# A language-model tower on one core: pairs of attention-value products evicted together, signs of the norm shift on GpSimd, residual sums by tile

## The chip, the cores and the metric

The kernel runs on one core of a Trainium2 chip. The metric is the device time of one execution in microseconds (us). An execution was also taken by the hardware profiler, and the rows below come from that one. The engines are named as the profile names them: PE is TensorE (matmul), PEld its weight load, DVE is VectorE, ACT is ScalarE, POOL is GpSimd, SP is SyncE.

## What is computed

128 sequences of 128 tokens go through an embedding lookup (rows of 256 floats) and one layer of two blocks, each with a residual sum.

```
h = table[x]                                             # 128 x 128 x 256
h = h + attention(layernorm(h), 16 heads of 64, band of 64 tokens back, biases)
h = h + ffn(layernorm(h))
    # ffn: a second attention of 16 heads of 16 (softmax over the query axis), then
    # z @ Wo, l2 norm, @ Wff, l2 norm, gelu
```

Products are made in two halves: every float32 operand is split into a high and a low float16, and three products (high x high, high x low, low x high) are summed.

## The kernel before

A *group* is four sequences (T = 4 tiles of 128 tokens); there are 32 groups. The work is a software pipeline written out by hand: an *iteration* has eight *steps* (s = 0 to 7), and the table `AT` gives for each kind of job the step in which its n-th job runs, counted from the group's own start. So in one iteration four neighbouring groups are in flight (`d` = -1, 0, 1, 2). Iterations run from -1 to 33, and those at both ends hold only some of the groups.

The kinds of job that matter here, with their number in a group:

- `xT`, `k`, `q`, `v` (2, 8, 8, 8): transposes of the normed input and the three projections. `k`, `q` and `v` take six matmuls of 512 columns each.
- `sm` (8 *units*, each half the heads of one tile): scores, their maximum (DVE, L678), the exponential (ACT, L547). POOL then masks it twice (L367, L372), rounds it to a high half (L378) and subtracts for the low half (L381, tile `e_lo`, semaphore `e_l`).
- `pv` (16): each unit's product with the values, in two jobs of four heads (g = 0, 1). A job writes 4 x 66 columns to one bank. Column 64 of each head is the row sum.
- `o` (8): four transposes of the unit's divided result `o_f`.
- `wo` (4): output projection of a tile. DVE adds the residual tile `res1` (L628) and takes the statistics of the second norm.
- `x2T`, `qk2`, `v2`, `z`, `wf` (4 each) and `s2` (8): the second block.

**Banks.** All these jobs but the scores share a ring of four PSUM banks (`RG`). A job's bank is its number in the steady order, modulo 4 (`BANK`). The function `before_on_bank` finds the job that had the bank last, and PE waits until that one's result has been taken out (`done`). One iteration holds 74 jobs, so the count does not close at its end: from one iteration to the next the distance between two users of a bank is 2 for `x2T` 0 and `k` 4 in step 0, and 6 for two others, where it is 4 elsewhere.

**Order.** Every engine runs its own list step by step. PE's step is: `for_max` of the unit (scores for the maximum, L815 and L820), the jobs of the first part (`FIRST`: `x2T`, `k`, `wo` in even steps, `qk2`, `k`, `xT`, `wf` in odd ones), the scores again (L842), the second block's scores (L856), the maxima subtracted (L828), the jobs of the second part (`SECOND`: `z` or `v2`, `pv` twice, `q`, `v`, `o`), and `less_max2` (L864). DVE's function `rest` takes the low halves out of the banks. For `pv` it runs once a job: a reciprocal of four row sums (L617), a wait for it, and a product that writes half of `o_f` (L619). In step 1, between its two parts, stands `first_norm`, which takes the statistics of the next group (L644 to L651).

**Norm shifts.** The normed value is x * rstd + shift with shift = -mean * rstd. DVE multiplies the mean by -1 (L636 and L650) before it adds the epsilon; POOL raises to the power -0.5 (L396, L401) and multiplies (L398, L404); ACT applies it (L519, L532).

**POOL's list** in a step: mask and split of the unit before, then the gather of a new group's rows (step 0, four indirect DMAs at L390), the first norm's part (step 1), the second norm's part (steps of `wo`), the l2 norms (step 3), the gather of the residual rows (step 4, four indirect DMAs at L430), and in step 5 the output sum `y` (L437) and one add of the constant row to all four residual tiles (L440).

Of the kernel before, what the change touches and what calls it, by code (L numbers as in the profile page):

```python
# [8 lines left out]
ALU = mybir.AluOpType  # L9
# [10 lines left out]
def tower_kernel(nc, tok, table, wq, bq, wk, bk, wv, bv, wo, bo, wq2, wk2, wv2, wo2, wff, out):  # L20
# [27 lines left out]
          "pv": [w + 1 for w in range(W) for _ in range(2)],  # L48
          "o": [w + 1 for w in range(W)],
          "wo": [6 + 2 * t for t in range(T)],  # L50
          "x2T": [8 + 2 * t for t in range(T)],
# [26 lines left out]

    STEADY = [job for s in range(STEPS) for part in range(2) for job in jobs(s, SPAN, part)]
    BANK = {(kind, n): p % 4 for p, (kind, _, n) in enumerate(STEADY)}  # L80
    LOOP = (3, NG - 1)

# [13 lines left out]
    with ctx:  # L96
# [3 lines left out]
        def sem(name):  # L100
            return ctx.enter_context(nc.semaphore(name))
# [143 lines left out]

        made = {kind: sem(f"made_{kind}") for kind in AT if kind not in ("sm", "s2")}
        high = {kind: sem(f"high_{kind}") for kind in ("x2T", "qk2", "k", "q", "v", "o", "z", "xT")}
# [15 lines left out]
        def count(it, per, d, n):  # L263

            return it * per + (n - d * per)
# [62 lines left out]
        def _(pool):  # L328
# [31 lines left out]
            def iteration(it, live):  # L360
                for s in range(STEPS):
# [31 lines left out]
                    if s == 1 and -1 in live:  # L393

                        pool.wait_ge(ln1_eps, count(it, 1, -1, 1))
                        nc.gpsimd.tensor_tensor(rstd[:, 0, :], rstd[:, 0, :], pow_half[:], ALU.pow).then_inc(ln1_rs, 1)  # L396
                        pool.wait_ge(ln1_rs, count(it, 1, -1, 1))
                        nc.gpsimd.tensor_tensor(shift[:, 0, :], mv[:, 0, :, 0], rstd[:, 0, :], ALU.mult).then_inc(ln1_sh, 1)  # L398
                    for d, t in at("wo", s, live):
                        pool.wait_ge(ln2_eps, count(it, T, d, t + 1))  # L400
                        nc.gpsimd.tensor_tensor(rstd[:, 1, t:t + 1], rstd[:, 1, t:t + 1], pow_half[:, 0:1],  # L401
                                                ALU.pow).then_inc(ln2_rs, 1)
                        pool.wait_ge(ln2_rs, count(it, T, d, t + 1))
                        nc.gpsimd.tensor_tensor(shift[:, 1, t:t + 1], mv[:, 1, t, 0:1], rstd[:, 1, t:t + 1],  # L404
                                                ALU.mult).then_inc(ln2_sh, 1)
                    if s == 3 and 2 in live:
# [26 lines left out]
                    if s == 5 and 2 in live:  # L433
# [3 lines left out]
                        nc.gpsimd.tensor_tensor(y[:], y[:], h3[:], ALU.add).then_inc(out_sum, 1)  # L437
                    if s == 5 and 0 in live:
                        pool.wait_ge(gathered2, count(it, 16 * T, 0, 16 * T))
                        nc.gpsimd.tensor_tensor(res1[:], res1[:], c_all[:].unsqueeze(1).broadcast_to([P, T, D]),  # L440
                                                ALU.add).then_inc(res1_ok, 1)

# [117 lines left out]
        def _(dve):  # L560
# [17 lines left out]
            dve.wait_ge(consts, 7)  # L578

            def rest(it, kind, d, n):  # L580

# [33 lines left out]
                elif kind == "pv":  # L615
                    pv = b[:, 0:4 * VW].rearrange("p (g d) -> p g d", d=VW)
                    nc.vector.reciprocal(rsum[:, n % 2], pv[:, :, HD]).then_inc(o_r, 1)  # L617
                    dve.wait_ge(o_r, count(it, 2 * W, d, n + 1))
                    nc.vector.tensor_tensor(o_f[:, n % 2], pv[:, :, 0:HD],  # L619
                                            rsum[:, n % 2].unsqueeze(2).broadcast_to([P, 4, HD]),  # L620
                                            ALU.mult).then_inc(done[kind], 1)
                elif kind == "wo":
                    if n == 0:
                        dve.wait_ge(res1_ok, count(it, 1, d, 1))
                        ge(dve, h3_in, count(it, 16, d, 0))
# [9 lines left out]
                    dve.wait_ge(ln2_mv, count(it, T, d, n + 1))  # L635
                    nc.vector.tensor_scalar(mv[:, 1, n, 0:1], mv[:, 1, n, 0:1], -1.0, None, ALU.mult)  # L636
                    nc.vector.tensor_scalar(rstd[:, 1, n:n + 1], mv[:, 1, n, 1:2], LN_EPS, None,  # L637
                                            ALU.add).then_inc(ln2_eps, 1)

            def first_norm(it):  # L640
                dve.wait_ge(gathered, count(it, 16 * T, -1, 16 * T))
                ge(dve, xn_ok, count(it, T, -1, 0))
                for t in range(T):
                    nc.vector.bn_stats(st6[:, 0, t], rows[:, t]).then_inc(ln1_st, 1)  # L644
                dve.wait_ge(ln1_st, count(it, T, -1, T))
                dve.sem_inc(dve_past, 1)
                for t in range(T):
                    nc.vector.bn_aggr(mv[:, 0, t], st6[:, 0, t]).then_inc(ln1_mv, 1)
                dve.wait_ge(ln1_mv, count(it, T, -1, T))
                nc.vector.tensor_scalar(mv[:, 0, :, 0], mv[:, 0, :, 0], -1.0, None, ALU.mult)  # L650
                nc.vector.tensor_scalar(rstd[:, 0], mv[:, 0, :, 1], LN_EPS, None, ALU.add).then_inc(ln1_eps, 1)  # L651
# [274 lines left out]
```

## Time and profile before

| | |
|---|---|
| median of 3 runs | 3072.68 us (3070.48 to 3076.77) |
| the profiled execution | 3075.16 us, of which the span from first to last instruction is 3073.4 us |
| PE busy | 2920.9 us (95%) |
| PEld busy | 1872.8 us (61%) |
| DVE busy | 2386.8 us (78%), 4621 instructions |
| ACT busy | 1815.7 us (59%) |
| POOL busy | 1895.2 us (62%), 1913 instructions |
| granted TensorE clock, mean | 0.989 of full speed |

A matmul's record runs from its start to its modelled end, so that neighbouring matmuls overlap: those of 512 columns last 0.38 us each and follow each other every 0.21 or 0.22 us. An idle stretch of PE in the trace is therefore shorter than the delay of the next start: a delay of up to some 0.17 us does not show as idle at all. Delays are better read from the starts of the same sequence of rows at two places.

### The profile page before, as it was taken

The numbers are of one execution on the slowest core, as the hardware profiler recorded it, in microseconds if no ns is written. First come the engines' busy times: TensorE is split into PE (matmuls) and PEld (weight loads), VectorE is DVE, ScalarE is ACT, GpSimd is POOL, SyncE is SP. The second block draws the span as 40 slices with busy tenths as digits, with TensorE's granted clock in tenths as the row PEclk, the third lists the DMA queues.
The fourth block names the chain that finished last, engine by engine and source line by source line (L and its number), as shares of the span: only waits on it lengthen the run. The fifth ranks groups of instructions, "written<-read, shape, count | busy, mean of one in ns | idle before, by whom it ended". The sixth has DMA issues, their size and how long they took to land. (4 is left out here: it accounts for less than half of the span.)

```text
span 3073.4 us, 90311 instructions
## 1 busy us (share of the span) xinstructions
PE 2920.9 (95%) x37582; PEld 1872.8 (61%) x37582; DVE 2386.8 (78%) x4621; ACT 1815.7 (59%) x3340; POOL 1895.2 (62%) x1913
## 2 busy tenths in 40 slices
PE   3999999999999999999999999999999999999985
PEld 1566666666666666666666666666666666666652
DVE  3678888788888788778788888778787887887774
ACT  2456655666655666655666655666665666665644
POOL 2666666666666666566666666666666666656651
PEclk8999999999999999999999999999999999999997
DMA  2021122212212212212221222221212222212212
GB/s 86 15 43 50 36 50 50 53 47 50 40 46 50 56 46 47 43 43 50 57 45 48 43 43 50 57 48 45 44 42 50 57 50 43 46 39 50 50 43 49
DMA packets 315992, 145.68 MB, mean 47 GB/s; under 512 B 283841, under 2 KB 302530, under 8 KB 315586
## 3 DMA queue, kind: packets, MB, share of 16 engines
q1 hardware_dynamic: 303298, 106.34, 16.4%
q0 software_dynamic: 12288, 33.57, 3.8%
q8 instruction: 299, 4.90, 0.7%
q14 instruction: 107, 0.88, 0.1%
HBM read 39.20 MB, written 16.78 MB: 18 GB/s over the span
## 5 line engine op out<-in xcount | busy, mean ns | idle before, releaser
L381 POOL TENSOR_TENSOR e_lo<-e_f,e_hi 128x1024 f16<-128x1024 f32 x256 | 545.0, 2129 | 21.9
L547 ACT ACTIVATE e_f<-scores 128x1024 f32<-128x1024 f32 x256 | 262.7, 1026 | 284.4 <-PE scores L828 270.2
L367 POOL TENSOR_SCALAR_AFFINE_SELECT e_f<-e_f 128x1024 f32<-128x1024 f32 x256 | 281.5, 1100 | 199.9 <-ACT e_f L547 199.2
L478 ACT ACTIVATE q_hi<-ring,bias_qk 128x512 f16<-128x512 f32 x256 | 175.9, 687 | 385.9 <-PE ring L712 385.9
L712 PE MATMUL ring<-xT_hi,w_hi 128*128 128x512 f16 x1024 | 389.6, 380 | 7.2 <-DVE oT_lo L609 5.0
L712 PE MATMUL ring<-xT_lo,w_hi 128*128 128x512 f16 x1024 | 389.1, 380 | 0.0
L712 PE MATMUL ring<-xT_hi,w_lo 128*128 128x512 f16 x1024 | 388.9, 380 | 0.0
L656 DVE TENSOR_REDUCE sum<-f 128x8 f32<-128x1024 f32 x256 | 309.3, 1208 | 4.8 <-ACT f L512 4.8
L693 DVE TENSOR_REDUCE neg_max<-scores 128x8 bf16<-128x1024 f32 x256 | 310.9, 1214 | 2.4 <-PE scores L856 2.0
L678 DVE TENSOR_REDUCE neg_max<-scores 128x8 bf16<-128x1024 f32 x256 | 310.7, 1214 | 1.0 <-PE scores L820 1.0
L599 DVE SCALAR_TENSOR_TENSOR q_lo<-ring,bias_qk,q_hi 128x512 f16<-128x512 f32 x256 | 191.6, 748 | 149.6 <-ACT q_hi L478 149.4
L378 POOL CAST e_hi<-e_f 128x1024 f16<-128x1024 f32 x256 | 265.3, 1036 | 50.7 <-POOL e_f L372 50.7
L712 PE MATMUL ring<-wo_hi,oT_lo 128*128 128x256 f16 x1024 | 279.1, 273 | 0.0
L712 PE MATMUL ring<-wo_hi,oT_hi 128*128 128x256 f16 x1024 | 279.1, 273 | 0.0
L712 PE MATMUL ring<-wo_lo,oT_hi 128*128 128x256 f16 x1024 | 279.1, 273 | 0.0
L401 POOL TENSOR_TENSOR rstd<-rstd,pow_half 128x1 f32<-128x1 f32 x128 | 71.7, 560 | 323.8 <-DVE rstd L637 323.8
L599 DVE SCALAR_TENSOR_TENSOR k_lo<-ring,bias_qk,k_hi 128x512 f16<-128x512 f32 x256 | 192.2, 751 | 100.8 <-ACT k_hi L478 100.4
L512 ACT ACTIVATE f<-scores 128x1024 f32<-128x1024 f32 x256 | 263.2, 1028 | 11.0 <-PE scores L864 5.5
L478 ACT ACTIVATE k_hi<-ring,bias_qk 128x512 f16<-128x512 f32 x256 | 175.9, 687 | 153.3 <-PE ring L712 153.3
L604 DVE TENSOR_TENSOR v_lo<-ring,v_hi 128x512 f16<-128x512 f32 x256 | 176.5, 690 | 102.1 <-ACT v_hi L481 102.1
L712 PE MATMUL ring<-v_hi,e_hi 128*128 128x66 f16 x2048 | 216.7, 195 | 32.9 <-issue 32.7
L481 ACT ACTIVATE v_hi<-ring 128x512 f16<-128x512 f32 x256 | 152.8, 597 | 155.4 <-PE ring L712 155.4
(151 smaller groups left out, 8619.6 us busy)
## 6 DMA issues: line engine op xcount, KB each, us to landing
h<-h SPq DMA_DIRECT2D x32, 512.0 KB, 3.5
out_dram<-y SPq DMA_DIRECT2D x32, 512.0 KB, 2.8
rows<-in_L_tok_weight_dram,idx POOLq DMA_INDIRECT x128
res<-in_L_tok_weight_dram,idx POOLq DMA_INDIRECT x128, 2.8
qk2T<-qk SPq DMA_TRANSPOSE x128, 4.3
q_hi<-in_L_attn_Wq_dram SPq DMA_DIRECT2D x1, 1024.0 KB
q_lo<-in_L_attn_Wk_dram SPq DMA_DIRECT2D x1, 1024.0 KB
k_hi<-in_L_attn_Wv_dram SPq DMA_DIRECT2D x1, 1024.0 KB
```

Source lines behind the costliest of these rows:

```text
L367: nc.gpsimd.affine_select(out=ef, in_=ef, compare_op=ALU.is_ge, fill=0.0, base=0, pattern=[[0, 2 * C4], [1, P]], channel_multiplier=-1).th ...
L378: nc.gpsimd.tensor_copy(e_hi[:, w % 2].rearrange("p b c n -> p (b c n)"), e_f[:, w % 2].rearrange("p b c n -> p (b c n)")).then_inc(e_h, 1)
L381: nc.gpsimd.tensor_tensor(e_lo[:, w % 2].rearrange("p b c n -> p (b c n)"), e_f[:, w % 2].rearrange("p b c n -> p (b c n)"), e_hi[:, w % 2 ...
L478: nc.scalar.activation(hi[:, n], b, ACT.Identity, bias=bias_qk[:, w, n:n + 1]).then_inc(high[kind], 1)
L512: nc.scalar.activation(f[:, t % 2, c].rearrange("p (b m) n -> p b (m n)", b=2), EF[:], ACT.Exp, scale=SCALE2).then_inc(f_exp, 2)
L547: nc.scalar.activation(e_f[:, w % 2].rearrange("p b c n -> p b (c n)"), AB[:], ACT.Exp, scale=SCALE1).then_inc(e_exp, 1)
L599: nc.vector.scalar_tensor_tensor(out=lo[:, n], in0=b, scalar=bias_qk[:, w, n:n + 1], in1=hi[:, n], op0=ALU.add, op1=ALU.subtract).then_inc ...
L604: nc.vector.tensor_tensor(v_lo[:, t, hs, 0:HD], b.rearrange("p (h d) -> p h d", d=HD), v_hi[:, t, hs, 0:HD], ALU.subtract).then_inc(done[k ...
L656: nc.vector.tensor_reduce(out=sum2[:, t % 2, c * 8:(c + 1) * 8], in_=f[:, t % 2, c], op=ALU.add, axis=AX.X).then_inc(f_sum, 1)
L678: nc.vector.tensor_reduce(out=neg_max[:, w % 2], in_=AB[:].rearrange("p b (c n) -> p b c n", c=C4), op=ALU.max, axis=AX.X, negate=True).th ...
L693: nc.vector.tensor_reduce(out=neg_max2[:, v % 2], in_=EF[:].rearrange("p b (c n) -> p b c n", c=4), op=ALU.max, axis=AX.X, negate=True).th ...
L712: ins = MM(dst, x, w, start=n == 0, stop=n == 3 * len(a) - 1, skip_group_check=True)
```

## The change

- **Pairs.** DVE's `rest` does nothing for the first `pv` job of a unit. After the second it takes one reciprocal of 8 row sums and one product of 8 heads x 64 columns out of two neighbouring banks, and raises `done["pv"]` by 2.
- **Banks.** So that a unit's two `pv` jobs have neighbouring banks, `BANK` is now filled by a walk over the steady order: a `pv` pair takes the neighbouring pair whose later last use is longest ago, every other job the bank used longest ago. The walk moves nine bank waits of an iteration to another job, in steps 0, 5 and 6.
- **Signs.** DVE's two multiplications by -1 are gone. POOL's product becomes a two-step op (mean times rstd from a per-partition operand, times -1). For the first norm it is four instructions of one column in place of one of four columns.
- **Residual sums.** The add of the constant row runs on one tile of 256 columns in each of the steps 5, 6, 7 and 0 (`res1` in `AT`), behind the other work of POOL's step. DVE waits for each tile's own sum.

```diff
+          "res1": [5 + t for t in range(T)],
...
-    BANK = {(kind, n): p % 4 for p, (kind, _, n) in enumerate(STEADY)}
+    BANK, used = {}, [0, 1, 2, 3]
+    for p, (kind, _, n) in enumerate(STEADY):
+        if kind == "pv" and n % 2 == 1:
+            b = BANK[kind, n - 1] + 1
+        elif kind == "pv":
+            b = min(range(3), key=lambda x: max(used[x:x + 2]))
+        else:
+            b = used.index(min(used))
+        BANK[kind, n], used[b] = b, p + 4
...
-                        nc.gpsimd.tensor_tensor(shift[:, 0, :], mv[:, 0, :, 0], rstd[:, 0, :], ALU.mult).then_inc(ln1_sh, 1)
+                        for t in range(T):
+                            sh = nc.gpsimd.tensor_scalar(shift[:, 0, t:t + 1], mv[:, 0, t, 0:1], rstd[:, 0, t:t + 1],
+                                                         -1.0, ALU.mult, ALU.mult)
+                        sh.then_inc(ln1_sh, 1)
...
-                        nc.gpsimd.tensor_tensor(shift[:, 1, t:t + 1], mv[:, 1, t, 0:1], rstd[:, 1, t:t + 1],
-                                                ALU.mult).then_inc(ln2_sh, 1)
+                        nc.gpsimd.tensor_scalar(shift[:, 1, t:t + 1], mv[:, 1, t, 0:1], rstd[:, 1, t:t + 1], -1.0,
+                                                ALU.mult, ALU.mult).then_inc(ln2_sh, 1)
...
-                    if s == 5 and 0 in live:
-                        pool.wait_ge(gathered2, count(it, 16 * T, 0, 16 * T))
-                        nc.gpsimd.tensor_tensor(res1[:], res1[:], c_all[:].unsqueeze(1).broadcast_to([P, T, D]),
-                                                ALU.add).then_inc(res1_ok, 1)
+                    for d, t in at("res1", s, live):
+                        pool.wait_ge(gathered2, count(it, 16 * T, d, 16 * T))
+                        nc.gpsimd.tensor_tensor(res1[:, t], res1[:, t], c_all[:], ALU.add).then_inc(res1_ok, 1)
...
+            def pair(w):
+
+                return RG[:, BANK["pv", 2 * w]:BANK["pv", 2 * w] + 2]
...
                 elif kind == "pv":
-                    pv = b[:, 0:4 * VW].rearrange("p (g d) -> p g d", d=VW)
-                    nc.vector.reciprocal(rsum[:, n % 2], pv[:, :, HD]).then_inc(o_r, 1)
-                    dve.wait_ge(o_r, count(it, 2 * W, d, n + 1))
-                    nc.vector.tensor_tensor(o_f[:, n % 2], pv[:, :, 0:HD],
-                                            rsum[:, n % 2].unsqueeze(2).broadcast_to([P, 4, HD]),
-                                            ALU.mult).then_inc(done[kind], 1)
+                    if n % 2 == 0:
+                        return
+                    pv = pair(n // 2)[:, :, 0:4 * VW].rearrange("p b (g d) -> p b g d", d=VW)
+                    nc.vector.reciprocal(rsum[:], pv[:, :, :, HD]).then_inc(o_r, 1)
+                    dve.wait_ge(o_r, count(it, W, d, n // 2 + 1))
+                    nc.vector.tensor_tensor(o_f[:], pv[:, :, :, 0:HD], rsum[:].unsqueeze(3).broadcast_to([P, 2, 4, HD]),
+                                            ALU.mult).then_inc(done[kind], 2)
                 elif kind == "wo":
+                    dve.wait_ge(res1_ok, count(it, T, d, n + 1))
                     if n == 0:
-                        dve.wait_ge(res1_ok, count(it, 1, d, 1))
...
-                    nc.vector.tensor_scalar(mv[:, 1, n, 0:1], mv[:, 1, n, 0:1], -1.0, None, ALU.mult)
...
-                nc.vector.tensor_scalar(mv[:, 0, :, 0], mv[:, 0, :, 0], -1.0, None, ALU.mult)
```

PE's list in step 0 of an iteration: the transposes of the `x2T` job, then the first matmul of `k` 4, then the first of `wo` 1, with the semaphores that each waits for. Before:

```order
L784 MATMUL ring<-ident,x 128x128 [waits x2_ok,done_v]
L784 MATMUL ring<-ident,x 128x128
L712 MATMUL ring<-xT_hi,w_hi 128x512 [waits done_o]
L712 MATMUL ring<-xT_lo,w_hi 128x512
L712 MATMUL ring<-xT_hi,w_lo 128x512
...
L712 MATMUL ring<-wo_hi,oT_hi 128x256 [waits done_o,done_pv]
```

With the change:

```order
L799 MATMUL ring<-ident,x 128x128 [waits x2_ok,done_q]
L799 MATMUL ring<-ident,x 128x128
L727 MATMUL ring<-xT_hi,w_hi 128x512 [waits done_v]
L727 MATMUL ring<-xT_lo,w_hi 128x512
L727 MATMUL ring<-xT_hi,w_lo 128x512
...
L727 MATMUL ring<-wo_hi,oT_hi 128x256 [waits done_o]
```

The bank waits have moved by one job: `x2T` 0 waits for the last `q` in place of the last `v`, `k` 4 for the last `v` in place of the last `o`, and `wo` 1 for the last `o`.

DVE's list in step 1, from the first norm to the low half of `q` (`rstd` takes the variance plus epsilon, `neg_max` is the second block's maximum). Before:

```order
L650 TENSOR_SCALAR mv<-mv 128x4
L651 TENSOR_SCALAR rstd<-mv 128x4
L693 TENSOR_REDUCE neg_max<-scores 128x8
L617 RECIPROCAL rsum<-ring 128x4
L619 TENSOR_TENSOR o_f<-ring,rsum 128x256
L617 RECIPROCAL rsum<-ring 128x4
L619 TENSOR_TENSOR o_f<-ring,rsum 128x256
L599 SCALAR_TENSOR_TENSOR q_lo<-ring,bias_qk,q_hi 128x512
```

With the change:

```order
L666 TENSOR_SCALAR rstd<-mv 128x4
L708 TENSOR_REDUCE neg_max<-scores 128x8
L635 RECIPROCAL rsum<-ring 128x8
L637 TENSOR_TENSOR o_f<-ring,rsum 128x512
L615 SCALAR_TENSOR_TENSOR q_lo<-ring,bias_qk,q_hi 128x512
```

Eight instructions have become five.

## Rows read from the trace of the kernel before

**Rows 1.** One iteration, all engines: window and its us, busy of each engine, clock, DMA share, GB/s

```profile
1516.00:1607.70 91.70, 90.19 (x1178) 58.09 (x1177) 73.97 (x145) 56.30 (x104) 58.97 (x60) 1.00 0.22 48
```

**Rows 2.** Waits of PE over the span: us in total, times, longest us

```profile
PE ring L776 <- DVE o_f L619: 22.1, 34, 2.1
...
PE ring L712 <- DVE oT_lo L609: 5.0, 31, 0.2
```

**Rows 3.** Timeline of PE, steps 0 and 2: start, us, line, op [idle before, releaser]

```profile
1517.34 0.39 PE L820 MATMUL scores<-k_hi,q_hi 64*128 64x128 f16 x8
...
1518.32 0.39 PE L712 MATMUL ring<-xT_hi,w_hi 128*128 128x512 f16 x1 [0.16 <-DVE oT_lo L609]
...
1540.57 0.39 PE L820 MATMUL scores<-k_hi,q_hi 64*128 64x128 f16 x8
...
1541.16 0.38 PE L712 MATMUL ring<-xT_hi,w_hi 128*128 128x512 f16 x1
```

**Rows 4.** Timeline of DVE around the end of step 7

```profile
1516.97 0.69 DVE L604 TENSOR_TENSOR v_lo<-ring,v_hi 128x512 f16<-128x512 f32 x1 [0.45 <-ACT v_hi L481]
1517.58 0.68 DVE L609 TENSOR_TENSOR oT_lo<-ring,oT_hi 128x512 f16<-128x512 f32 x1
```

**Rows 5.** Timeline of PE, from a `v` job to the `o` job, steps 7 and 1

```profile
1515.93 0.38 PE L712 MATMUL ring<-w_hi,xT_lo 128*128 128x512 f16 x1
1516.14 0.60 PE L776 MATMUL ring<-ident,o_f 128*128 128x128 f32 x4
...
1538.52 0.38 PE L712 MATMUL ring<-w_hi,xT_lo 128*128 128x512 f16 x1
1539.35 0.63 PE L776 MATMUL ring<-ident,o_f 128*128 128x128 f32 x4 [0.45 <-DVE o_f L619]
```

**Rows 6.** Timeline of DVE, step 1

```profile
1532.99 0.75 DVE L599 SCALAR_TENSOR_TENSOR k_lo<-ring,bias_qk,k_hi 128x512 f16<-128x512 f32 x1 [0.21 <-ACT k_hi L478]
...
1536.74 0.17 DVE L650 TENSOR_SCALAR mv<-mv 128x4 f32<-128x4 f32 x1
1536.82 0.16 DVE L651 TENSOR_SCALAR rstd<-mv 128x4 f32<-128x4 f32 x1
...
1538.03 0.17 DVE L617 RECIPROCAL rsum<-ring 128x4 f32<-128x4 f32 x1
...
1538.57 0.17 DVE L617 RECIPROCAL rsum<-ring 128x4 f32<-128x4 f32 x1
```

**Rows 7.** Groups of DVE by shape: count, busy us, mean ns, idle before

```profile
L619 DVE TENSOR_TENSOR o_f<-ring,rsum 128x256 f32<-128x256 f32 x512 | 217.1, 424 | 17.6
...
L604 DVE TENSOR_TENSOR v_lo<-ring,v_hi 128x512 f16<-128x512 f32 x256 | 176.5, 690 | 102.1 <-ACT v_hi L481 102.1
```

**Rows 8.** Timelines of POOL and PE, steps 4 and 5

```profile
1580.14 2.13 POOL L381 TENSOR_TENSOR e_lo<-e_f,e_hi 128x1024 f16<-128x1024 f32 x1
...
1582.37 0.19 PE L712 MATMUL ring<-v_hi,e_hi 128*128 128x66 f16 x1 [0.90 <-issue]
```

**Rows 9.** Groups of POOL by shape: residual sum, power, product, scalar op

```profile
L440 POOL TENSOR_TENSOR res<-res,c_all 128x1024 f32<-128x1024 f32 x32 | 75.4, 2355 | 0.0
...
L396 POOL TENSOR_TENSOR rstd<-rstd,pow_half 128x4 f32<-128x4 f32 x32 | 32.9, 1029 | 190.2 <-DVE rstd L651 190.2
L404 POOL TENSOR_TENSOR shift<-mv,rstd 128x1 f32<-128x1 f32 x128 | 24.2, 189 | 10.0
L409 POOL TENSOR_SCALAR inv<-ss 128x4 f32<-128x4 f32 x32 | 7.7, 239 | 186.6 <-ACT square L503 186.6
```

**Rows 10.** Timeline of PE in the first iteration: `v` 0 begins, then `k` 1

```profile
63.67 0.38 PE L712 MATMUL ring<-w_hi,xT_hi 128*128 128x512 f16 x1
...
65.39 0.39 PE L712 MATMUL ring<-xT_hi,w_hi 128*128 128x512 f16 x1 [0.27 <-DVE q_lo L599]
```

**Rows 11.** Timelines of DVE and POOL, step 6 of iteration 31

```profile
2966.83 2.33 DVE L666 TENSOR_TENSOR v2n<-v,rsum 128x128 f32<-128x128 f32 x2
...
2966.68 2.13 POOL L381 TENSOR_TENSOR e_lo<-e_f,e_hi 128x1024 f16<-128x1024 f32 x1
```

## What the change should do to the time

> **What bounds the kernel.** I read the window of one iteration first, then the list of what PE waited for, then the timelines of PE at each place in an iteration where it starts late, and there the timelines of the engines it waits for. The window [rows 1] shows an iteration of 91.7 us in which PE is busy for 90.19, at the full granted clock (1.00, the 2.4 GHz level). DVE is busy for 73.97, POOL for 58.97. PE is the bound, and the change takes no matmul away: all that it can give is in PE's late starts. DVE's saved work by itself (256 products of 0.690 us for 512 of 0.424, and 256 reciprocals) is worth nothing unless PE waits for DVE there.
>
> The wait list and the timelines show three late starts in an iteration, always the same:
>
> - **Step 0, `k` 4.** From the scores' row to the first matmul of `k` 4 it is 1518.32 - 1517.34 = 0.98 us. The same three jobs take 1541.16 - 1540.57 = 0.59 us in step 2 [rows 3]. So 0.39 us are lost, of which the trace shows 0.16 as idle. It happens 31 times [rows 2]. The cause is the bank count that does not close: `x2T` 0 waits for the last `v`, whose low half ends at 1516.97 + 0.69 = 1517.66, and `k` 4 for the last `o`, which ends at 1518.26 [rows 4].
> - **Step 1, `o` 0.** The `o` job starts 0.83 us after the last matmul of `v`, against 0.21 in step 7 [rows 5]: 0.62 us late. PE waits for `o_f` 34 times in all [rows 2]; five are `o` 3 to 7 of the last group, where no `q` and `v` jobs stand in between, so 29 are this one. The DVE chain behind it starts when ACT hands over `k` 5's high half (the 0.21 us of idle ahead of `k_lo`) and from there runs without a gap through the first norm to `o_f` [rows 6].
> - **Step 5, `pv` 8.** PE stands still for 0.90 us [rows 8]. "Issue" hides the releaser, but `e_lo` of POOL ends at 1580.14 + 2.13 = 1582.27, 0.10 us before.
>
> **Part by part.**
>
> *Banks.* `x2T` 0 now waits for the last `q`, `k` 4 for the last `v`. That `v` is out at 1517.66 [rows 4], and `k` 4 without any delay starts 0.59 us after the scores' row, at 1517.93 [rows 3]: 0.27 us to spare. All 0.39 us go: 31 x 0.39 = **-12.1 us**. Bounds: -12.1 and 0. `wo` 1 waits for the last `o`, out at 1518.26, and comes six matmuls after 1517.93: no wait. In step 5 and 6 `pv` 9 now waits for `wf` 0 and `pv` 11 for `wo` 0, both jobs of the first part of their step, with all score matmuls in between: nothing.
>
> *Pairs.* In step 1 the first round of reciprocal and product goes: 1538.57 - 1538.03 = 0.54 us [rows 6]. The one that stays is longer by the difference between 512 and 256 columns out of PSUM, 0.690 - 0.424 = 0.27 us [rows 7], where the price of 512 is that of `v_lo`, which also reads one PSUM and one SBUF operand. Net 0.27 us. The multiplication by -1 stood ahead of it on the same chain: 1536.82 - 1536.74 = 0.08 us [rows 6]. `o` 0 is 0.35 us less late: 29 x 0.35 = **-10.2 us**. 0.27 us stay, because the chain from `k` 5 is still too long. Bounds: a pair at twice the price of a half (0.85 us) saves 0.12 + 0.08, 29 x 0.20 = -5.8; all of the lateness gone would be 29 x 0.62 = -18. In the other steps the `q` and `v` jobs cover the pair. Only in step 5, where PE and not DVE is late, does the pair start later than the first half did, and there it has two jobs of six matmuls to hide behind.
>
> *Signs.* On the path of `pv` 8: in step 4 POOL waits for DVE's `rstd`, takes the power and the shift, then issues four gathers and only then masks the unit that `pv` 8 needs. DVE's chain there starts at `k` 0 of the same iteration, so it moves along with PE. It loses a multiplication (0.08 us, taken as in [rows 6]). POOL's shift goes from a product of 0.189 us to a scalar op, for which the nearest row is the one of 0.239 [rows 9]. 31 x (0.05 - 0.08) = **-0.9 us**. Bounds: no dearer than now, 31 x -0.08 = -2.5; as dear as the power over four columns, 1.03 us [rows 9], 31 x (0.84 - 0.08) = +23.6. I take the scalar op, since a power is another routine than two multiplications. The Trainium skill speaks against this move: its page "GPSIMD Engine Reference", section "Engine selection", sends elementwise work to VectorE, GpSimd being some two times slower on two-input ops. By that, DVE's 0.17 us [rows 6] would become 0.34 on POOL, the term +8, and the whole sum 9 us worse. The rows here say otherwise for this size: the product that is there anyway takes 0.189 us [rows 9], and the sign rides on it.
>
> *Residual sums.* The four-tile add (2.355 us) becomes four of some 0.6 us [rows 9]. It stands behind the `e_lo` that `pv` 8 waits for, so `pv` 8 gains nothing. The next unit's mask in step 5 starts 1.75 us earlier; nobody waits for it. The other tiles stand behind the second norm's shift in steps 6 and 0, and lengthen POOL's way to the next mask by 0.6 us, which its slack (58.97 of 91.7 us busy [rows 1]) takes. DVE needs tile t two to six steps later. **0 us** in the steady state.
>
> *First iteration.* With only one group in flight, the new banks put `q` 2 right behind `k` 2 on one bank. A bank comes free 65.39 - 63.67 = 1.72 us after its job ends [rows 10], and nothing stands between: +1.7 us. `k` 4 right after the last `v` costs some 0.2 more than now, since the scores that follow wait for DVE anyway. The first norm's shift is four POOL ops in place of one, with PE waiting: some +0.5. **+2.4 us**, bounds 0 and +5.
>
> *Last iterations.* Four of the five late `o` jobs gain 0.35 us, the one of step 5 loses some 0.1: -1.3. In step 6 of iteration 31 DVE's `v2n` takes 2.33 us, to 2969.16; it lies against POOL's subtraction, which ends at 2966.68 + 2.13 = 2968.81 [rows 11]. With POOL 1.75 us earlier the subtraction ends near 2967.06, and PE gets `v2n` some 1.5 us earlier. The page "SBUF — State Buffer" of the Trainium skill, section "Who interferes with whom", has the reason: a VectorE instruction with two SBUF inputs and a GpSimd instruction that reads SBUF take turns on one port, and the later one is blocked. By it the pair's product, with one input in PSUM, is safe. **-2.8 us**, bounds 0 and -5.
>
> **Sum.** -12.1 - 10.2 - 0.9 + 2.4 - 2.8 = -23.6 us. The profiled execution took 3075.16 us: 3051.6. The median of the runs shown lies 2.5 us below it, so I predict **3049 us**, 0.8% less.
>
> **Rivals.**
>
> 1. *The gain is given back at `pv` 8.* PE arrives 0.74 us earlier and waits that much longer for `e_lo`. Only the ends remain: -1.3 us, 3071. For it: `pv` 8 is the largest late start and nothing in the change shortens its chain by much. Against: the chain hangs on `k` 0 of step 4, after both places, and moves with PE. Chance 0.07.
> 2. *Half.* The two-bank product is as dear as two, and part of the 0.27 us to spare at `k` 4 is missing: some -12 us, 3061. Chance 0.10.
> 3. *Slower by GpSimd's shift.* The per-partition operand makes the shift dearer than any small op in the rows, ahead of the gathers of step 4, and PE pays at `pv` 8, once an iteration. It cancels the rest (-22.7 us) at a shift of 0.189 + 0.08 + 22.7 / 31 = 1.0 us; at 1.3 us it is 31 x 1.03 = +31.9, or 3082. For it: no row shows this form. Against: 0.189 and 0.239 us [rows 9]. Chance 0.05.
> 4. *All of `o` 0's lateness goes*, because the chain from `k` 5 shortens at a place that I don't see: -18 in place of -10.2, 3041. Chance 0.03.
>
> **Chances and range.** The forecast has 0.75. About 0.2% (6 us) is what a measurement of this kernel can tell from no change. Faster by more: forecast, rival 4 and most of rival 2, 0.86. Same: rival 1 and the rest, 0.09. Slower: 0.05. The range reaches down to rival 4 (3040) and up to rival 2 with a shift that is 0.15 us dearer than taken (61 + 5: 3066); what lies outside is rivals 1 and 3.
>
> **What would show it.** PE's wait for `oT_lo` in step 0 is gone from the list, and the scores' row to `k` 4 takes 0.59 us. `o` 0 is still late, by under 0.3 us, and its idle is near 0.1. `pv` 8 idles 0.9 us as before. The pair's product takes 0.69 us, the reciprocal 0.18, POOL's shift 0.24, DVE is busy for some 110 us less. The prediction is wrong if `pv` 8's idle grows by 0.7 (rival 1) or with the shift's price (rival 3), if a new late start appears behind a bank of steps 5 and 6, or if the product of the pair takes 0.85.

## The result, and the profile after

| | before | changed |
|---|---|---|
| median, us | 3073.03 (4 runs, 3070.48 to 3076.77) | 3054.86 (4 runs, 3051.44 to 3055.70) |
| ratio, 95% interval | | 0.9938 (0.9921 to 0.9955) |
| profiled execution, span | 3075.16, 3073.4 | 3054.31, 3052.6 |

The change takes 18.2 us by the medians and 20.9 by the profiled executions; 23.6 were predicted. The *period* below is the time from the first `xT` transpose of an iteration to that of the next, as a median over 28 iterations: 91.73 us before, 91.04 with the change.

The page, part 1 (busy time, share, instructions), and the list of what PE waited for (us, times, longest):

```profile
PE 2912.2 (95%) x37582; PEld 1873.7 (61%) x37582; DVE 2325.7 (76%) x3949; ACT 1816.6 (60%) x3340; POOL 1945.0 (64%) x2105
```

```profile
PE ring L727 <- issue: 32.6, 33, 2.6
...
PE ring L791 <- DVE o_f L637: 14.4, 34, 1.9
...
PE ring L812 <- DVE v2n L681: 8.0, 6, 3.3
```

The 31 short waits for `oT_lo` [rows 2] are gone (two others, of `wo` in the last iterations, have come, 0.9 us together). `o_f` still holds PE 34 times, but for 14.4 us in place of 22.1. The third late start, `pv` 8, stands under "issue" (L727) as before. The timeline of PE at the three places:

```profile
1484.56 0.19 PE L727 MATMUL ring<-v_hi,e_hi 128*128 128x66 f16 x1 [0.86 <-issue]
...
1511.27 0.39 PE L835 MATMUL scores<-k_hi,q_hi 64*128 64x128 f16 x8
...
1511.86 0.38 PE L727 MATMUL ring<-xT_hi,w_hi 128*128 128x512 f16 x1
...
1532.05 0.38 PE L727 MATMUL ring<-w_hi,xT_lo 128*128 128x512 f16 x1
1532.64 0.63 PE L791 MATMUL ring<-ident,o_f 128*128 128x128 f32 x4 [0.21 <-DVE o_f L637]
```

The first row is `pv` 8 of the iteration before. `k` 4 follows the scores' row after 0.59 us (0.98 in [rows 3]), `o` 0 follows the last `v` matmul after 0.59 us (0.83 in [rows 5]), `pv` 8 idles 0.86 us, 0.85 in most iterations (0.90 in [rows 8]): 0.39 + 0.24 + 0.05 = 0.68 us, which leaves 0.01 of the fall of the period (0.69).

The groups that answer to [rows 7] and [rows 9] (busy us, mean ns), of DVE and of POOL:

```profile
L637 DVE TENSOR_TENSOR o_f<-ring,rsum 128x512 f32<-128x512 f32 x256 | 177.1, 692 | 27.4 <-DVE rsum L635 0.9
...
L635 DVE RECIPROCAL rsum<-ring 128x8 f32<-128x8 f32 x256 | 51.6, 202 | 74.3 <-PE ring L727 71.8
```

```profile
L453 POOL TENSOR_TENSOR res<-res,c_all 128x256 f32<-128x256 f32 x128 | 93.0, 726 | 0.0
...
L417 POOL TENSOR_SCALAR shift<-mv,rstd 128x1 f32<-128x1 f32 x128 | 34.2, 267 | 12.9
```

### The profile page after: what moved, and what is told of

It reads as the page before. It is cut to its first block and busy times, and to the rows that moved or that the text cites. A ratio compares the mean times of both kernels' runs of the same rounds, so it can differ in the third digit from the quotient of the medians.

```text
span 3052.6 us, 90439 instructions
## 1 busy us (share of the span) xinstructions
PE 2912.2 (95%) x37582; PEld 1873.7 (61%) x37582; DVE 2325.7 (76%) x3949; ACT 1816.6 (60%) x3340; POOL 1945.0 (64%) x2105
## 5 line engine op out<-in xcount | busy, mean ns | idle before, releaser
L727 PE MATMUL ring<-xT_hi,w_hi 128*128 128x512 f16 x1024 | 389.6, 380 | 4.1 <-DVE k_lo L615 1.6
L727 PE MATMUL ring<-xT_lo,w_hi 128*128 128x512 f16 x1024 | 389.6, 380 | 0.0
L727 PE MATMUL ring<-xT_hi,w_lo 128*128 128x512 f16 x1024 | 389.6, 380 | 0.0
L727 PE MATMUL ring<-wo_hi,oT_hi 128*128 128x256 f16 x1024 | 279.1, 273 | 0.9 <-DVE oT_lo L625 0.9
L727 PE MATMUL ring<-wo_hi,oT_lo 128*128 128x256 f16 x1024 | 279.1, 273 | 0.0
L727 PE MATMUL ring<-wo_lo,oT_hi 128*128 128x256 f16 x1024 | 279.1, 273 | 0.0
L727 PE MATMUL ring<-v_hi,e_hi 128*128 128x66 f16 x2048 | 216.2, 195 | 32.8 <-issue 32.6
```

Source lines behind the costliest of these rows:

```text
L727: ins = MM(dst, x, w, start=n == 0, stop=n == 3 * len(a) - 1, skip_group_check=True)
```

## The experiments

The theory: three late starts of PE in an iteration, each with a chain of its own, paid apart, and nothing else counts. The main rival: fewer DVE instructions, or a lighter list on POOL, are a gain of their own. The ratio is to runs of the kernel before taken beside each run; their medians lie between 3072.36 and 3073.33 us, so times of different runs can be compared to about 1 us.

| run | median, us | ratio to before, 95% | period, us |
|---|---|---|---|
| banks alone | 3062.52 | 0.9970 (0.9959 to 0.9982) | 91.34 |
| banks and pairs | 3060.16 | 0.9962 (0.9948 to 0.9975) | 91.15 |
| signs alone | 3073.57 | 1.0001 (0.9992 to 1.0010) | 91.62 |
| residual tiles alone | 3073.13 | 1.0002 (0.9993 to 1.0011) | 91.74 |
| change, old wait back | 3069.87 | 0.9990 (0.9981 to 0.9999) | 91.52 |
| change, shift twice | 3052.80 | 0.9937 (0.9923 to 0.9950) | 91.01 |
| change, gathers in step 5 | 3063.02 | 0.9971 (0.9960 to 0.9981) | 91.24 |
| change, gathers and tiles later | 3018.14 | 0.9824 (0.9811 to 0.9838) | 90.03 |
| change, stats early | 3042.34 | 0.9901 (0.9886 to 0.9916) | 90.63 |
| before, stats early | 3054.81 | 0.9940 (0.9926 to 0.9954) | 91.10 |
| change, two reciprocals | 3057.60 | 0.9951 (0.9937 to 0.9964) | 91.07 |
| all moves | 3005.31 | 0.9781 (0.9768 to 0.9794) | 89.64 |

### The parts, one at a time

**Banks alone**: the kernel before with the walk that fills `BANK`.

```diff
-    BANK = {(kind, n): p % 4 for p, (kind, _, n) in enumerate(STEADY)}
+    BANK, used = {}, [0, 1, 2, 3]
...
```

> The kernel before with the new walk that fills the banks, and nothing else of the change. Theory (three late starts of PE in an iteration, each paid apart): the scores' row of step 0 to the first matmul of k 4 falls from 0.98 to 0.59 us, o 0 stays 0.62 us late and pv 8 idles 0.9 us; 31 x 0.39 = -12.1 us, and the first iteration gives back 2 to 3.4 us because q 2 shares a bank with k 2: -9 to -10 us in all, 3063. Rival (the gain is DVE's relief, the bank wait only shows where PE would have been held anyway): within 3 us of the kernel before, and the iteration stays at 91.73 us.

Measured 10.3 us less, and the period falls by 0.39 us. On its timeline of PE, `k` 4 is on time and `o` 0 as late as ever (0.84 us):

```profile
1511.14 0.39 PE L828 MATMUL scores<-k_hi,q_hi 64*128 64x128 f16 x8
...
1511.73 0.38 PE L720 MATMUL ring<-xT_hi,w_hi 128*128 128x512 f16 x1
...
1531.92 0.38 PE L720 MATMUL ring<-w_hi,xT_lo 128*128 128x512 f16 x1
1532.76 0.63 PE L784 MATMUL ring<-ident,o_f 128*128 128x128 f32 x4 [0.46 <-DVE o_f L627]
```

**Banks and pairs**: the changed kernel with the signs and the residual sum as before.

```diff
-                        nc.gpsimd.tensor_scalar(shift[:, 1, t:t + 1], mv[:, 1, t, 0:1], rstd[:, 1, t:t + 1], -1.0,
-                                                ALU.mult, ALU.mult).then_inc(ln2_sh, 1)
+                        nc.gpsimd.tensor_tensor(shift[:, 1, t:t + 1], mv[:, 1, t, 0:1], rstd[:, 1, t:t + 1],
+                                                ALU.mult).then_inc(ln2_sh, 1)
...
-                    for d, t in at("res1", s, live):
+                    if s == 5 and 0 in live:
...
+                    nc.vector.tensor_scalar(mv[:, 1, n, 0:1], mv[:, 1, n, 0:1], -1.0, None, ALU.mult)
```

> The new banks and the pairs; signs on DVE and the residual sum of four tiles as before. Theory: o 0 starts 0.17 us earlier than in the run with the banks alone (one round of 0.54 us goes, the one that stays is 0.27 us dearer for its product and 0.10 us for the step from the reciprocal to the product): 29 x 0.17 = -5 us against the banks alone, so -14 us against the kernel before, 3058. DVE's busy time falls by some 40 us. Rival (the pair brings nothing on the chain, a product of two banks being as dear as two of one): equal to the banks alone, -9 us. Rival (DVE's relief is the source): nearly all of the change's -18 us.

Measured 2.4 us less than with the banks alone, about half of what was expected. The period falls by 0.19 us (0.17 expected), and `o` 0 follows after 0.65 us. What differs is the iterations that a stall and a lower clock make longer (last section), called long from here on: over the period they took 7.6 us in the profiled execution here, 4.5 with the banks alone. That they also part the medians is likely, but not shown for the executions without a trace. In all five executions here the mean granted clock was 0.988; the one execution of the banks alone with that clock took 3065.83 us, 5.7 more.

**Signs alone**, on the kernel before:

```diff
-                        nc.gpsimd.tensor_tensor(shift[:, 1, t:t + 1], mv[:, 1, t, 0:1], rstd[:, 1, t:t + 1],
-                                                ALU.mult).then_inc(ln2_sh, 1)
+                        nc.gpsimd.tensor_scalar(shift[:, 1, t:t + 1], mv[:, 1, t, 0:1], rstd[:, 1, t:t + 1], -1.0,
+                                                ALU.mult, ALU.mult).then_inc(ln2_sh, 1)
...
-                    nc.vector.tensor_scalar(mv[:, 1, n, 0:1], mv[:, 1, n, 0:1], -1.0, None, ALU.mult)
```

> The kernel before with the signs moved to GpSimd, and nothing else. Theory: DVE's chain to o 0 loses 0.08 us in each of 29 iterations, and pv 8 some 0.04 us in 31: -2.3 - 1.2 = -3.5 us, the first iteration gives back 0.7 us for four shifts in place of one: some -3 us, 3070, at the edge of what can be told. Rival (the shift on POOL is on the path of pv 8 with all of its 0.267 us in place of 0.189): 31 x (0.08 - 0.08) = 0 at pv 8, -2 us in all. Rival (slower, through POOL's port or its four shifts ahead of a mask): above the kernel before.

No difference can be told: a miss by the median. The period does fall, by 0.11 us (`o` 0 after 0.77 us in place of 0.83, `pv` 8 idle 0.84 in place of 0.90), 3.4 us in 31 iterations. The profiled execution gives 1.9 us back in the first iteration (read at `pv` 8 of the second group) and has 2.1 us more of long iterations.

**Residual tiles alone**, on the kernel before:

```diff
-                    if s == 5 and 0 in live:
-                        pool.wait_ge(gathered2, count(it, 16 * T, 0, 16 * T))
+                    for d, t in at("res1", s, live):
+                        pool.wait_ge(gathered2, count(it, 16 * T, d, 16 * T))
...
```

> The kernel before with the residual sums one tile at a time, and nothing else. Theory: the iteration stays at 91.73 us, since the sum stands behind the part of POOL's list that pv 8 waits for; in the last iterations DVE's v2n no longer lies against POOL's subtraction: -1 to -2 us, not to be told from no change. Rival (POOL's list is on the path of every step, as its late e_lo before pv 8 suggests): the iteration falls or grows by 0.1 us or more, 3 us or more in all.

The period is 91.74 us: nothing in the steady state, as expected. So the periods of the parts add up: 0.39 + 0.19 + 0.11 + 0 = 0.69.

**The old wait put back** into the changed kernel, where the banks no longer need it:

```diff
+                    if kind == "k" and n == 4 and 1 in live_in(it):
+                        pe.wait_ge(done["o"], count(it, W, 1, 7))
```

> The changed kernel, with the old bank wait put back alone: in each iteration k 4 waits again for the last o of the step before, although that o now has another bank. Theory (the wait is what the new banks took away, and nothing else about them matters): the scores' row to k 4 goes back to 0.98 us, the iteration from 91.05 to 91.44 us, 31 x 0.39 = +12 us against the changed kernel: 3067. Rival (the place of the products in the banks matters, not the wait): within 3 us of the changed kernel, 3055.

It costs 15.0 us, the period 0.48: the wait it is, not the place of the products. `k` 4 comes 1.07 us after the scores' row, 0.09 more than in the kernel before; this job now has two waits, and why the second costs the 0.09 was not tried.

### Why `o` 0 is late

**Stats early**, in the changed kernel: `bn_stats` of the first norm at the start of DVE's step 1.

```diff
-            def first_norm(it):
+            def first_stats(it):
                 dve.wait_ge(gathered, count(it, 16 * T, -1, 16 * T))
...
+                    if s == 1 and -1 in live:
+                        first_stats(it)
                     for kind, d, n in jobs(s, live, 0):
                         if kind in ("x2T", "qk2", "k", "xT"):
```

> The changed kernel with the first norm's four bn_stats (1.40 us) moved from behind k 5's low half to the start of DVE's step 1, ahead of the low half of qk2, where DVE stands still for 0.89 us. Theory (o 0 is still 0.38 us late because DVE's chain from k 5 is too long): the chain loses 1.40 us and gets 0.3 us of delay back, o 0 starts 0.21 us after the last v matmul as everywhere: 29 x 0.38 = -11 us against the changed kernel, 3044, iteration 90.67 us. Rival (the low half of qk2, 0.5 us later, delays the second block's scores through the transposing transfer): a new wait of PE for qk2T in step 2 or 4, no gain. Rival (o 0 waits for ACT or the bank, not for the chain): no change.

12.5 us less than the changed kernel, the period 0.41 less. PE's list of waits has `o_f` only at the end of the program:

```profile
PE ring L795 <- DVE o_f L637: 7.5, 5, 1.9
```

**The same move in the kernel before**, without the change:

> The kernel before with the first norm's four bn_stats at the start of DVE's step 1, and nothing of the change. Theory (the pair and the sign work only by shortening DVE's chain to o 0, and this shortens the same chain by 1.1 us net, more than the 0.62 us by which o 0 is late): the whole lateness goes, 29 x 0.62 = -18 us, 3054.5, as much as the whole change, with 512 small products and the signs still on DVE. Rival (fewer DVE instructions are a gain of their own, the chain is only part of it): less than -12 us, since the chain loses 1.1 us but DVE stays as busy.

3054.81 us: as much as the whole change, with all 512 small products and the signs still on DVE. Its timelines of DVE and of PE in step 1:

```profile
1527.63 0.17 DVE L617 RECIPROCAL rsum<-ring 128x4 f32<-128x4 f32 x1
1527.84 0.42 DVE L619 TENSOR_TENSOR o_f<-ring,rsum 128x256 f32<-128x256 f32 x1
1528.18 0.17 DVE L617 RECIPROCAL rsum<-ring 128x4 f32<-128x4 f32 x1
1528.39 0.42 DVE L619 TENSOR_TENSOR o_f<-ring,rsum 128x256 f32<-128x256 f32 x1
```

```profile
1529.65 0.38 PE L716 MATMUL ring<-w_hi,xT_lo 128*128 128x512 f16 x1
1529.86 0.60 PE L780 MATMUL ring<-ident,o_f 128*128 128x128 f32 x4
```

`o_f` is ready over 1 us before `o` 0, which follows after 0.21 us. Fewer instructions are therefore no gain of their own. With the chain short enough the pairs are worth nothing: the changed kernel with the same move has a period 0.47 us shorter than this one, of which the bank wait is 0.39 and `pv` 8 is 0.07 (its idle is 0.84 us there, 0.91 here).

**Two reciprocals**, one for each bank, ahead of the changed kernel's product:

```diff
-                    nc.vector.reciprocal(rsum[:], pv[:, :, :, HD]).then_inc(o_r, 1)
+                    for g in range(2):
+                        half = nc.vector.reciprocal(rsum[:, g], pv[:, g, :, HD])
+                    half.then_inc(o_r, 1)
```

> The changed kernel with two reciprocals of four row sums, one bank each, ahead of the one product of both banks. In the kernel before, a product starts 0.20 us after the start of its reciprocal of four, in the changed kernel 0.30 us after that of eight. Theory A (the reciprocal that reads two banks is what is dearer): each reciprocal of four takes 0.17 us as before, the product starts 0.20 us after the second one's start, some 0.28 us after the first, and o_f ends 0.02 us earlier than in the changed kernel. Theory B (the product that reads two banks starts later): the product starts 0.30 us after the second reciprocal's start, 0.38 us after the first, and o 0 is 0.08 us later: +2.3 us. The time is within 3 us of the changed kernel (3055) by both; the starts decide.

DVE's timelines, of the changed kernel and of this one:

```profile
1531.50 0.20 DVE L635 RECIPROCAL rsum<-ring 128x8 f32<-128x8 f32 x1
1531.80 0.69 DVE L637 TENSOR_TENSOR o_f<-ring,rsum 128x512 f32<-128x512 f32 x1
```

```profile
1529.53 0.24 DVE L636 RECIPROCAL rsum<-ring 128x4 f32<-128x4 f32 x2
1529.87 0.69 DVE L639 TENSOR_TENSOR o_f<-ring,rsum 128x512 f32<-128x512 f32 x1
```

The product starts 0.34 us after the first reciprocal, between the theories (0.28 and 0.38). The gap from the end of the reciprocals to the product stays at 0.10 us, where the small product in the fence further up starts 0.04 us after its reciprocal's end (1527.84 - 1527.80). So reading one bank each does not bring the old step back, and the larger part seems to hang on the product; `o` 0 follows after 0.63 us, 0.04 later. The run doesn't settle it. Nor does it part the two banks from the size: the product that starts later also has 512 columns in place of 256.

### Why `pv` 8 is late

**Shift twice**, in the changed kernel:

```diff
+                        nc.gpsimd.tensor_scalar(spare[:, t:t + 1], mv[:, 1, t, 0:1], rstd[:, 1, t:t + 1], -1.0,
+                                                ALU.mult, ALU.mult)
```

> The changed kernel with POOL's shift of the second norm made twice (once into a place that nothing reads; four more instructions in an iteration, one of them ahead of the gathers of step 4). In the changed kernel the shift became 0.08 us dearer and the gap from it to the first gather 0.10 us shorter. Theory 1 (the gather's issue runs beside the shift and hides 0.1 us of it, no more): each second shift adds 0.15 to 0.22 us on the way to pv 8, +5 to +7 us against the changed kernel, 3060 to 3062, and the idle of pv 8 grows from 0.85 to 1.0 or 1.07 us. Theory 2 (the gather's issue hides all of it): no change, 3055.

Theory 2: no change. POOL's timelines in step 4, of the changed kernel and of this one:

```profile
1563.81 0.55 POOL L414 TENSOR_TENSOR rstd<-rstd,pow_half 128x1 f32<-128x1 f32 x1 [3.12 <-DVE rstd L653]
1564.46 0.27 POOL L417 TENSOR_SCALAR shift<-mv,rstd 128x1 f32<-128x1 f32 x1
1565.21 1.12 POOL L443 DMA_INDIRECT res<-in_L_tok_weight_dram,idx  x1 [0.49 <-issue]
```

```profile
1562.55 0.55 POOL L415 TENSOR_TENSOR rstd<-rstd,pow_half 128x1 f32<-128x1 f32 x1 [3.14 <-DVE rstd L656]
1563.20 0.26 POOL L418 TENSOR_SCALAR spare<-mv,rstd 128x1 f32<-128x1 f32 x1
1563.44 0.26 POOL L420 TENSOR_SCALAR shift<-mv,rstd 128x1 f32<-128x1 f32 x1
1563.97 1.10 POOL L446 DMA_INDIRECT res<-in_L_tok_weight_dram,idx  x1 [0.27 <-issue]
```

From the power to the first gather it is 1.40 and 1.42 us: the gap takes up the second shift whole (0.49 falls to 0.27), and `pv` 8 idles 0.81 us (0.85 in the changed kernel). The price of the shift could not reach `pv` 8.

**Gathers in step 5**, behind the mask and split that `pv` 8 needs:

```diff
-                    if s == 4 and 0 in live:
+                    if s == 5 and 0 in live:
                         pool.wait_ge(idx2_in, count(it, 16, 0, 16))
```

> The changed kernel with the four gathers of the residual rows moved from the end of POOL's step 4 to step 5, behind the mask and split that pv 8 waits for. Theory (the gathers, 5 us of POOL between the exponential and the mask, are the whole cause of the last late start of an iteration, and of the odd iterations that are 1.7 us longer): e_lo ends some 5 us earlier, pv 8 idles no more; 31 x 0.85 to 31 x 1.02 us and 4 to 6 us of odd iterations: -30 to -37 us against the changed kernel, 3018 to 3025. Rival (the shift and power of the second norm, or the mask itself, end late too, so that the gathers cover less): -10 us or less. Rival (the gathers are late for the next mask instead, since the sum y and a residual tile follow them): the idle moves to pv 10 of step 6, no change.

Slower by 8.2 us than the changed kernel: the theory's time was missed, and the last rival's idle came. The execution with the trace was the fastest of eight (3055.96 to 3068.16 us), so it shows what happens and not the whole loss. `pv` 8 waits no more, but the residual tile of step 5 now waits 3 us for the gathers to land, with the next mask behind it. POOL's, DVE's and PE's timelines:

```profile
1580.58 0.73 POOL L453 TENSOR_TENSOR res<-res,c_all 128x256 f32<-128x256 f32 x1 [2.96 <-DMA res<-in_L_tok_weight_dram,idx]
1581.26 1.09 POOL L377 TENSOR_SCALAR_AFFINE_SELECT e_f<-e_f 128x1024 f32<-128x1024 f32 x1
...
1583.38 1.04 POOL L388 CAST e_hi<-e_f 128x1024 f16<-128x1024 f32 x1 [0.19 <-POOL e_f L382]
1584.50 2.25 POOL L391 TENSOR_TENSOR e_lo<-e_f,e_hi 128x1024 f16<-128x1024 f32 x1
```

```profile
1583.71 1.05 DVE L681 TENSOR_TENSOR v2n<-v,rsum 128x128 f32<-128x128 f32 x2
```

```profile
1584.91 1.08 PE L812 MATMUL ring<-f,v2n 128*32 128x128 f32 x32 [0.26 <-DVE v2n L681]
...
1586.86 0.19 PE L727 MATMUL ring<-v_hi,e_hi 128*128 128x66 f16 x1 [0.86 <-issue]
```

`pv` 10 of step 6 idles 0.86 us in `pv` 8's place, behind an `e_lo` that ends at 1586.75; it does so in about half of the iterations. A wait comes on top: `v2n` takes 1.05 us beside POOL's cast and subtraction (0.49 where it runs alone). PE's list has 28 waits for it, where the changed kernel has 6 of 8.0 us (the idle of `pv` 10 stands under "issue"):

```profile
PE ring L812 <- DVE v2n L681: 23.9, 28, 3.3
PE ring L727 <- issue: 21.1, 21, 2.1
```

**Gathers and tiles later**: the residual tiles in steps 6, 7, 0 and 1, ahead of the second norm's part.

```diff
-          "res1": [5 + t for t in range(T)],
+          "res1": [6 + t for t in range(T)],
...
+                    for d, t in at("res1", s, live):
+                        pool.wait_ge(gathered2, count(it, 16 * T, d, 16 * T))
...
-                    if s == 4 and 0 in live:
+                    if s == 5 and 0 in live:
...
```

> The changed kernel with the gathers of the residual rows in POOL's step 5 as in the run before, and the residual tiles one step later (steps 6, 7, 0, 1), ahead of the second norm's part of POOL's step, so that nothing on POOL waits for the gathers to land. Theory (in the run before, the residual tile of step 5 waited 3 us for the landing, which put the next mask, and with it pv 10 and v2n, late): pv 8 and pv 10 idle no more, the iteration falls from 91.05 to 90.0 or 90.2 us, -26 to -32 us and the odd long iterations: 3018 to 3026. Rival (POOL is simply full in steps 5 and 6, its 4 gathers of 5 us have to be paid somewhere): pv 10 stays late, 3055 or more.

36.7 us less than the changed kernel, the period 1.01 us less (31 x 1.01 = 31.3); of the long iterations, 5.9 us in the changed kernel's profiled execution, 0.4 are left. So what held `pv` 8 was the gathers, and the run before had failed by the place of the tile.

**All moves**: both, with the first norm's shift as it was before the change.

```diff
...
+                nc.vector.tensor_scalar(mv[:, 0, :, 0], mv[:, 0, :, 0], -1.0, None, ALU.mult)
...
```

> The changed kernel with three more moves at once: the bn_stats early (o 0), the gathers in step 5 with the residual tiles a step later (pv 8), and the first norm's shift back in one product of four columns with the sign on DVE (first iteration). Theory (the three late starts are apart and add): -12.5 for o 0 as measured, -26 to -32 for pv 8, -1.5 for the first iteration: 3009 to 3015, an iteration of 89.6 to 89.8 us, in which PE never waits. Rival (with PE earlier everywhere another chain comes up, DVE's or ACT's in step 4 with its two table loads): 3025 or more.

3005.31 us, 2.2% less than the kernel before. The window of one iteration has PE busy all of its 89.64 us (columns as in [rows 1]):

```profile
1500.00:1589.64 89.64, 89.64 (x1184) 58.33 (x1180) 71.92 (x125) 56.26 (x105) 59.71 (x62) 1.00 0.25 49
```

## Why the prediction held

- **Banks: right.** 0.39 us an iteration, shown alone and by the wait put back.
- **Pairs: right in kind, mis-sized.** "Net 0.27 us" for the pair measured 0.19, and the sign 0.06 for 0.08; `o` 0 gained 0.24 us for 0.35, 29 x 0.24 = -7.0 in place of -10.2. The product took 692 ns as taken from `v_lo`. The term that failed is the step ahead of it: from the reciprocal's start to the product's it is 0.30 us now and was 0.20. What stayed of the lateness is 0.38 us for 0.27. So two things that the prediction expected to see did not come: `o` 0 is late by more than 0.3 us, and its idle is 0.21 us for 0.1. Nor did a third: DVE's busy time fell by 61 us for 110, which cost nothing.
- **Signs: right.** The shift measured 267 ns against the 239 of the scalar op. The prediction charged its growth to `pv` 8, and there it cost nothing, since it lay under the gather's gap: the path got shorter by DVE's multiplication alone, 31 x 0.05 = -1.6 for -0.9. The shift twice shows that even rival 3's mechanism had 0.2 us of cover. The Trainium skill's page "GPSIMD Engine Reference", section "Engine selection", gives its factor of two for two-input ops only and has one-input ops at roughly line rate. DVE's multiplication has one input, so the prediction's +8 does not follow from that page. No run has the same op on both engines: the sign added 78 ns to POOL's op (189 to 267), where DVE's multiplication of one column had lasted 153 ns.
- **Residual sums: right** at 0 in the steady state; 726 ns a tile for the 600 taken.
- **First iteration: +3.4 us for +2.4**, read at `pv` 8 of the second group (203.01 us before, 206.38 after). `q` 2 behind `k` 2 and the `k` 4 behind `v` give +1.2 in the run with the banks alone, counted from its first transpose. The four shifts cost more than the 0.5 taken, because PE waits for POOL twice there: from `bn_stats` to `xn` it is 4.39 us in place of 3.66, and `pv` 2 of the first group idles 0.98 us where it idled 0.25. The first rows came 0.3 us earlier in this execution, so some 1 us is left, and that is the clock: the matmuls of `k` 0 and `q` 0 ran longer at the 1.2 GHz level. Windows of 62 to 64 us, before and after (the third figure from the end is the granted clock):

```profile
62.00:64.00 2.00, 2.00 (x9) 0.86 (x8) 0.75 (x1) 0.82 (x2) 0.44 (x1) 0.81 0.36 115
```

```profile
62.00:64.00 2.00, 2.00 (x6) 0.70 (x5) 0.67 (x1) 0.69 (x1) 0.93 (x1) 0.50 0.33 96
```

   It is no effect of the change that the runs could show: with banks and pairs alone, where PE's wait ahead was as before (13.30 us), the clock was 0.50 in that window too, with the banks alone 1.00, and with the two reciprocals, where all lists up to there are those of the changed kernel, 0.77.
- **Last iterations: -4.6 us for -2.8**, from `pv` 8 of iteration 30 on. PE's waits for `v2n` fell by 1.7 us (1.5 predicted): in step 6 of iteration 31 `v2n` takes 1.51 us for 2.33 and PE waits 0.36 us for 1.10, and one later wait is gone. The five late `o` gave 0.4 us (1.3 predicted), and the new waits of `wo` for `oT_lo` took 0.9 back; the iteration in it gave 0.7. The rest, nearly 3 us, lies in stretches where PE is busy, and the clock differs there. The 52 us behind `pv` 8 of iteration 31, before and after:

```profile
2958.00:3010.00 52.00, 37.10 (x487) 25.44 (x488) 33.86 (x67) 19.97 (x40) 22.39 (x21) 0.93 0.22 51
```

```profile
2942.00:2994.00 52.00, 38.34 (x522) 26.62 (x523) 33.08 (x57) 22.27 (x48) 24.27 (x29) 1.00 0.24 57
```

   In the same 52 us the clock was 0.97 with the banks alone and 0.93 in the change with the old wait back, so the change alone does not set it.

The sum by the profiles is -19.7 (29 periods) + 3.4 - 4.6 = -20.9. The two ends missed in opposite directions, each in good part by the clock; that they partly cancel is luck. Rival 1 falls with the period, rival 2 with the product's 692 ns and the 0.59 us at `k` 4, rival 3 with the shift; rival 4 is what the early statistics do, which is no part of this change.

## What to carry to other kernels

Where one engine is busy nearly all the time, list its late starts within one steady iteration and find the chain of each; a change is worth what it takes off those, and in this kernel removing instructions elsewhere was worth nothing. Ask for each chain what stands in it that need not: moving four statistics to an idle hole gave 18 us, as much as the whole change, where halving 512 products gave some 5 (29 x 0.19), and four gathers in front of a mask cost twice those 18. When you move such a block, look for who waits for its results: the first try turned 30 us of expected gain into a loss of 8.

## What the runs showed of the hardware

- A product that waits for its reciprocal started 0.04 us after its end when it read one bank, 0.10 us when it read two, whether the reciprocals read one or two. The second also has twice the columns, and no run parts the two.
- A GpSimd op of one column of 0.27 us between a power and an indirect gather cost nothing: from the power to the gather it is 1.41, 1.40 and 1.42 us with a shift of 0.19, with one of 0.27 and with two.
- Twice in an execution, 14 iterations apart, the issue of a gather stalls, in the same two iterations in every trace with the gathers in step 4. The gap ahead of the second gather was 2.06 us here, 0.30 elsewhere, and `pv` 8 idled 2.61 us. POOL's timeline:

```profile
1288.65 1.12 POOL L443 DMA_INDIRECT res<-in_L_tok_weight_dram,idx  x1 [0.49 <-issue]
1291.84 0.95 POOL L443 DMA_INDIRECT res<-in_L_tok_weight_dram,idx  x1 [2.06 <-issue]
```

   After that idle stretch TensorE ran at a lower clock: seven matmuls of 512 columns followed each other every 0.43 us in place of 0.22 (the 1.2 GHz level). The stall makes that iteration 1.8 us longer, and the clock 1.7 more. The window behind that `pv` 8 (0.81 of the clock, 1.00 in [rows 1]):

```profile
1300.80:1310.00 9.20, 9.20 (x73) 5.30 (x74) 4.61 (x8) 3.65 (x6) 7.77 (x6) 0.81 0.31 116
```

   The clock fell at neither, at one or at both stalls of a traced execution (the banks alone, the changed kernel, banks and pairs), which is up to 3.4 us between two executions. With the gathers moved to step 5 no stall and no drop of this kind is seen in three traces. What holds the issue was not tried.
- `v2n`, with both inputs in SBUF, went from 0.49 to 1.05 us (gathers in step 5) and 1.51 us (the changed kernel, iteration 31) beside POOL's cast and subtraction, while the pair's product, with one input in PSUM, had a mean of 692 ns in all kernels with pairs. That agrees with the Trainium skill's page "SBUF — State Buffer", section "Who interferes with whom".
